# A vision-transformer tower on eight cores: the first pair of images worked image by image up to its scores, with other PSUM slots and another order of steps

## What was changed

The first pair is handled image by image up to its scores. Its x comes in two loads, one for each image, and the second is issued behind the weights of the attention and of the setup. Token product, transposes, norm, V and key-query product have versions for one image (`tok_image`, `h0_turn_image`, `image_stats`, `image_apply`, `rstd_image`, `turn_image`, `v_image`, `g_image` and the stores that go with them). The key-query products of one image, all heads, take one PSUM slot, where a pair took one slot for half of the heads; the list of slots is written out for all pairs. Semaphores that count pairs count one more (`nth`). The other pairs have the functions they had. The lists of all five engines are in another order from beginning to end. TensorE's list has 20 steps `(unread, 0)` in place of 28 and 24 steps `(unread, 1)` in place of 25; 13 stand ahead of the first token product in both.

```diff
@@ -312,29 +312,33 @@
             return slice(m * TOK + c * CH, m * TOK + (c + 1) * CH)
 
 
-        SLOTS = ["q0", "q1", "q2", "q3", "q4", "q5", "g0", "q6", "g1", "q7"]
-
-        def slot_of(kind, j, k):
-
-            return len(SLOTS) * (j - (kind == "g")) + SLOTS.index(f"{kind}{k}")
+        def nth(j, m=1):
+
+            return m if j == 0 else j + 1
+
+        SLOTS = [("image", 0, 0), ("q", 0, 0), ("q", 0, 1), ("q", 0, 2), ("image", 0, 1), ("q", 0, 3), ("q", 0, 4),
+                 ("q", 0, 5), ("g", 1, 0), ("q", 0, 6), ("g", 1, 1), ("q", 0, 7)]
+        for j in range(1, NP):
+            SLOTS += [("q", j, k) for k in range(6)]
+            if j + 1 < NP:
+                SLOTS += [("g", j + 1, 0), ("q", j, 6), ("g", j + 1, 1), ("q", j, 7)]
+            else:
+                SLOTS += [("q", j, 6), ("q", j, 7)]
 
         def slot_banks(kind, j, k):
 
-            return (2, 3) if slot_of(kind, j, k) % 2 == 0 else (4, 5)
+            return (2, 3) if SLOTS.index((kind, j, k)) % 2 == 0 else (4, 5)
 
         def free_slot(eng, kind, j, k):
 
-            s = slot_of(kind, j, k) - 2
-            while s >= -len(SLOTS):
-                n, what = s // len(SLOTS), SLOTS[s % len(SLOTS)]
-                before = n + (what[0] == "g")
-                if 0 <= before < NP:
-                    if what[0] == "g":
-                        eng.wait_ge(S["g_kept"], 4 * before + 2 * int(what[1]) + 2)
-                    else:
-                        eng.wait_ge(S["exp_done"], 16 * before + 2 * int(what[1]) + 2)
-                    return
-                s -= 2
+            s = SLOTS.index((kind, j, k)) - 2
+            if s < 0:
+                return
+            what, i, n = SLOTS[s]
+            if what == "q":
+                eng.wait_ge(S["exp_done"], 16 * i + 2 * n + 2)
+            else:
+                eng.wait_ge(S["g_kept"], 4 * i + 2 * n + 2)
 
         def load_block(eng, name):
 
-            def first_x(j, part):
-
-                thirds = ((0, 2, S["x_first"]), (2, 4, S["x_second"]), (4, PX_STEPS, x_ld[0]))
-                q0, q1, loaded = thirds[part] if j == 0 else (0, PX_STEPS, x_ld[j % 2])
-                sp.dma_start(x_px[j % 2][:, :, q0:q1, :], a["x"][j, :, :, q0:q1, :]).then_inc(loaded, 16)
+            def first_x(j, m):
+
+                if j == 0:
+                    sp.dma_start(x_px[0][:, m, :, :], a["x"][0, :, m, :, :]).then_inc((S["x_first"], x_ld[0])[m], 16)
+                else:
+                    sp.dma_start(x_px[j % 2][:, :, :, :], a["x"][j]).then_inc(x_ld[j % 2], 16)
+            def write_image_v(m):
+
+                sp.wait_ge(S["v_stored"], m + 1)
+                sp.dma_start(v_dram[0, m], v_lin[m * C:(m + 1) * C, :]).then_inc(S["v_image" if m else "v_written"], 16)
-                    (load, "tok"), (first_x, 0, 0), (first_x, 0, 1), (first_x, 0, 2), (load, "attn"), (load, "setup"),
-                    (first_x, 1, 0), (write_v, 0), (next_x, 2), (read_v, 0, 0), (write_v, 1), (read_v, 0, 1),
-                    (write_ctx, 0, 0), (next_x, 3), (write_ctx, 0, 1), (read_v, 1, 0), (load, "experts"), (read_v, 1, 1),
...
+                    (load, "tok"), (first_x, 0, 0), (load, "attn"), (load, "setup"), (first_x, 0, 1), (first_x, 1, 0),
+                    (next_x, 2), (write_image_v, 0), (write_image_v, 1), (read_v, 0, 0), (write_v, 1), (write_ctx, 0, 0),
+                    (read_v, 0, 1), (next_x, 3), (write_ctx, 0, 1), (load, "experts"), (read_v, 1, 0), (read_ctx, 0, 0),
...
+            def rstd_image(m):
+
+                pool.wait_ge(S["stat_a"], STATS["a"] * (m + 1))
+                nc.gpsimd.tensor_tensor(rstd["a"][0][:, m::2], ve["a"][0][:, m::2], half[:, m::2],
+                                        ALU.pow).then_inc(S["pow_a"], 1)
...
+            def tok_image(m):
+
+                if m == 0:
+                    pe.wait_ge(S["w_tok"], 16)
+                    pe.wait_ge(S["x_first"], 16)
+                else:
+                    pe.wait_ge(x_ld[0], 16)
+                    pe.wait_ge(S["xt_stored"], 1)
+                for q in range(PX_STEPS):
+                    last = mm(bank[0][m * C:(m + 1) * C, 0:TOK], w_tok[:, q, :], x_px[0][:, m, q, :],
+                              start=(q == 0), stop=(q == PX_STEPS - 1))
+                last.then_inc(S["tok_ready"], 1)
+
             def tok_part(j, q0, q1):
 
                 if q0 == 0:
-                    if j == 0:
-                        pe.wait_ge(S["w_tok"], 16)
-                        pe.wait_ge(S["x_first"], 16)
-                    else:
-                        pe.wait_ge(x_ld[j % 2], 16 * (j // 2 + 1))
-                    at_least(pe, S["v_stored"], j)
+                    pe.wait_ge(x_ld[j % 2], 16 * (j // 2 + 1))
+                    at_least(pe, S["v_stored"], nth(j - 1) + 1)
                     at_least(pe, S["wo_added"], j - WO_AFTER)
-                if j == 0 and q0 == 2:
-                    pe.wait_ge(S["x_second"], 16)
-                if j == 0 and q1 == PX_STEPS:
-                    pe.wait_ge(x_ld[0], 16)
                 for q in range(q0, q1):
...
+            def h0_turn_image(m):
+
+                pe.wait_ge(S["tok_stored"], m + 1)
+                r = slice(m * C, (m + 1) * C)
+                for c in range(2):
+                    g = 2 * c + m
+                    last = nc.tensor.transpose(bank[0][0:CH, 256 + g * C:256 + (g + 1) * C],
+                                               h_t[0][r, c * CH:(c + 1) * CH], ident[r, r])
+                last.then_inc(S["h0_ready"], 1)
...
+            def v_image(m):
+
+                pe.wait_ge(S["xt_stored"], m + 1)
+                r = slice(m * C, (m + 1) * C)
+                mm(bank[0][r, 0:TOK], wv_t[r, :], x_a[0][r, m * TOK:(m + 1) * TOK]).then_inc(S["v_ready"], 1)
...
+            def g_image(m):
+
+                pe.wait_ge(S["xt_stored"], m + 1)
+                needs("a")
+                free_slot(pe, "image", 0, m)
+                for k in range(2):
+                    for odd, b in enumerate(slot_banks("image", 0, m)):
+                        r = slice(odd * C, (odd + 1) * C)
+                        last = mm(bank[b][:, k * TOK:(k + 1) * TOK], a_w[r, k, :], x_a[0][r, m * TOK:(m + 1) * TOK])
+                        if k == 1:
+                            last.then_inc(S["g_ready"], 1)
...
-                pe.wait_ge(S["g_kept"], 4 * j + 2 * hh + 2)
+                pe.wait_ge(S["g_kept"], 4 * j + 2 * hh + 2 if j else 2 * m + 2)
                 free_slot(pe, "q", j, q)
...
+            def turn_image(m):
+
+                pe.wait_ge(S["ln_a"], m + 1)
+                for g in (m, 2 + m):
+                    last = nc.tensor.transpose(bank[0][:, g_cols(g)], y_a[:, g, :, :].rearrange("p k c -> p (k c)"),
+                                               ident[0:CH, 0:CH])
+                last.then_inc(S["xt_ready"], 1)
...
-                    (unread, 0), (unread, 0), (unread, 0), (unread, 0), (unread, 0), (tok_part, 0, 0, 2), (unread, 0),
-                    (unread, 0), (unread, 0), (unread, 0), (unread, 0), (unread, 0), (tok_part, 0, 2, 4),
-                    (tok_part, 0, 4, 6), (unread, 0), (h0_turn, 0), (unread, 0), (unread, 0), (unread, 0), (unread, 0),
-                    (unread, 0), (setup_a,), (setup_biases,), (unread, 0), (unread, 0), (turn_a, 0), (unread, 0),
-                    (setup_wqk,), (g_mm, 0, 0), (v_mm, 0), (setup_kqv,), (g_mm, 0, 1), (tok_part, 1, 0, 2), (setup_u, 0),
-                    (scores, 0, 0), (scores, 0, 1), (tok_part, 1, 2, 4), (tok_part, 1, 4, 6), (setup_u, 1),
-                    (turn_probs, 0, 0, 0), (turn_probs, 0, 0, 1), (scores, 0, 2), (scores, 0, 3), (setup_u, 2),
...
+                    (unread, 0), (unread, 0), (unread, 0), (unread, 0), (unread, 0), (tok_image, 0), (unread, 0),
+                    (h0_turn_image, 0), (unread, 0), (unread, 0), (unread, 0), (setup_a,), (unread, 0), (unread, 0),
+                    (turn_image, 0), (unread, 0), (v_image, 0), (g_image, 0), (tok_image, 1), (setup_biases,),
+                    (h0_turn_image, 1), (scores, 0, 0), (scores, 0, 1), (setup_wqk,), (turn_image, 1),
+                    (turn_probs, 0, 0, 0), (turn_probs, 0, 0, 1), (scores, 0, 2), (v_image, 1), (setup_kqv,),
+                    (tok_part, 1, 0, 2), (tok_part, 1, 2, 4), (tok_part, 1, 4, 6), (setup_u, 0), (turn_probs, 0, 0, 2),
+                    (h0_turn, 1), (turn_probs, 0, 0, 3), (setup_u, 1), (scores, 0, 3), (g_image, 1), (setup_u, 2),
+                    (turn_probs, 0, 1, 0), (turn_probs, 0, 1, 1), (setup_u, 3), (scores, 0, 4), (turn_a, 1),
+                    (turn_probs, 0, 1, 2), (scores, 0, 5), (weigh_v, 0, 0), (v_mm, 1), (g_mm, 1, 0), (scores, 0, 6),
...
+            def store_image_g(m, odd):
+
+                act.wait_ge(S["g_ready"], 2 * m + odd + 1)
+                src = bank[slot_banks("image", 0, m)[odd]][:, 0:PAIR].rearrange("p (k t) -> p k t", k=2)
```

(131 more changed lines are left out.)

303 lines of the change are left out of this document (116 added, 187 removed).

## What the kernel has to compute

```python
h = einsum('bnk,ek->bne', patches(x), W) + b               # tokens: 768 -> 64
n = layernorm(h)                                           # "a"
q = einsum('bsc,oc->bso', n, Wq)                           # 8 heads of 64
k = einsum('bsc,oc->bos', n, Wk)
v = einsum('bsc,oc->bos', n, Wv).reshape(b, s, KD)         # (64, 196) re-read as (196, 64)
attn = softmax(einsum('bhsd,bdt->bhst', q, k) * scale)
ctx = einsum('bhst,btd->bhsd', attn, v).transpose(0, 2, 1, 3).reshape(b, H * KD, s)
h = h + einsum('bcp,oc->bop', ctx, Wo).transpose(0, 2, 1)
h = h + moe_ffn(layernorm(h))                              # 8 experts, top 2
h = h + linear_attention_block(layernorm(h))               # layer 2: attention and MLP
h = h + routed_ffn(layernorm(h))                           # MLP on the 97 best tokens
```

## The kernel as it stood

| | us |
|---|---|
| median of 3 runs | 240.11 (240.1 to 240.94) |
| profiled execution, own time | 240.62 |
| its span on the slowest core (cores: 237.5 to 238.8) | 238.8 |
| TensorE busy | 232.6 (97%) |
| VectorE busy | 168.1 (70%) |
| ScalarE busy | 151.3 (63%) |
| GpSimd busy | 66.9 (28%) |
| TensorE's share of the chain that ended last | 90% |

### One profiled run, no edit

One profiled execution on the slowest core, in us unless ns is written; L12 is line 12 of the kernel. 1 busy time (PEld: TensorE's weight loads), 2 busy tenths in 40 slices (PEclk: granted clock), 3 DMA queues, 4 the chain that ended last, 5 costly groups with the idle time before them and its releaser, 6 DMA issues.

```text
span 238.8 us, 5292 instructions; the slowest of 8 cores (237.5 to 238.8 us)
## 1 busy us (share of the span) xinstructions
PE 232.6 (97%) x1846; PEld 174.0 (73%) x1846; DVE 168.1 (70%) x581; ACT 151.3 (63%) x462; POOL 66.9 (28%) x96
## 2 busy tenths in 40 slices
PE   7999999999999999999999989999999999999995
PEld 7886766667676666666757668669769759888994
DVE  0043797596779878986894645959876888897755
ACT  2003787777769875897455566576758854683950
POOL 6010010010010000299030042392284273534440
PEclk9999999999999999999999999999999999999999
DMA  6952600857711611413144727015024000000001
GB/s 132 306 200 53 174 5 21 220 152 230 213 46 38 160 46 42 118 50 101 45 127 111 142 61 137 0 8 133 1 40 101 0 0 3 1 3 0 17 4 50
DMA packets 12954, 19.65 MB, mean 82 GB/s; under 512 B 2488, under 2 KB 10336, under 8 KB 12416
## 3 DMA queue, kind: packets, MB, share of 16 engines
q1 hardware_dynamic: 12928, 19.31, 31.5%
HBM read 15.25 MB, written 4.06 MB: 81 GB/s over the span
## 4 chain that ended last, share of the span: by engine, by line
PE 90%; DMA 5%; DVE 3%; issue 1%; ACT 1%; SPq 0%; DVEq 0%; ACTq 0%
PE bank L545 70%; PE bank L687 10%; PE bank L635 3%; DMA x_px<-comb_scratch 3%; PE bank L711 3%; DMA comb_scratch<-comb_t 2%; PE bank L941 1%; PE bank L820 1%; PE bank L767 0%; DVE x_px L1555 0%; PE bank L627 0%; DVE x3b L1265 0%; DVE x L1265 0%; PE bank L840 0%; DVE ctx_sb L1265 0%
## 5 line engine op out<-in xcount | busy, mean ns | idle before, releaser
L1076 ACT ACTIVATE prob<-bank,nmax 98x196 f32<-98x196 f32 x128 | 52.8, 432 | 9.9 <-DVE nmax L1391 8.3
L1391 DVE TENSOR_REDUCE nmax<-bank 98x2 f32<-98x392 f32 x64 | 33.7, 555 | 8.1 <-PE bank L545 8.0
L687 PE MATMUL bank<-pack_tok,prob 98*98 98x98 f32 x256 | 28.9, 252 | 0.2
L545 PE MATMUL bank<-x_a,g_sb 64*98 64x196 f32 x256 | 28.0, 343 | 0.1
L687 PEld LDWEIGHTS bank<-pack_tok,prob 98*98 98x98 f32 x256 | 22.2, 127 | 7.9 <-issue 5.6
L1076 ACT ACTIVATION_READ_ACCUMULATOR prob<-bank,nmax 98x1 f32 x128 | 27.4, 214 | 0.0
L545 PEld LDWEIGHTS bank<-x_a,g_sb 64*98 64x98 f32 x256 | 19.1, 161 | 9.2 <-issue 8.3
L545 PE MATMUL bank<-prob_t,v_tok 98*64 98x392 f32 x128 | 24.4, 500 | 0.3 <-DVE ctx_sb L1265 0.2
L545 PE MATMUL bank<-x_in,w_hi 128*128 128x392 f32 x64 | 24.4, 382 | 0.1
L1130 ACT ACTIVATE hid<-bank,pack_late 128x392 f32<-128x392 f32 x32 | 17.0, 583 | 8.4 <-PE bank L545 8.3
L545 PE MATMUL bank<-x_in,w_lo 128*128 128x392 f32 x64 | 21.7, 340 | 0.0
(11 more groups left out here) (212 smaller groups left out, 495.6 us busy)
## 6 DMA issues: line engine op xcount, KB each, us to landing
x_px<-in_x_dram SPq DMA_DIRECT2D x3, 1176.0 KB, 8.3
ctx_scratch<-ctx_sb SPq DMA_DIRECT2D x16, 196.0 KB
ctx_r<-ctx_scratch SPq DMA_DIRECT2D x8, 392.0 KB, 3.8
x_px<-comb_scratch SPq DMA_DIRECT2D x4, 392.0 KB, 6.3
g_sb<-comb_scratch SPq DMA_DIRECT2D x4, 392.0 KB, 5.9
pack_experts<-in_experts_dram SPq DMA_DIRECT2D x1, 1536.0 KB, 9.0
x_px<-in_x_dram SPq DMA_DIRECT2D x3, 392.0 KB, 6.0
pack_setup<-in_setup_dram SPq DMA_DIRECT2D x1, 645.0 KB, 9.6
```

The costliest lines, as they stand in the source:

```text
L545: return nc.tensor.matmul(o, l, r, start=start, stop=stop)
L687: last = nc.tensor.transpose(bank[PT_BANK[t % 2]][0:CH, q * CH:(q + 1) * CH], p[:, 4 * hh + q, tc * CH:(tc + 1) * CH], ident[0:CH, 0:CH])
L1076: last = nc.scalar.activation(prob[c][0:CH, n * TOK:(n + 1) * TOK], bank[b][0:CH, i * TOK:(i + 1) * TOK], ACT.Exp, bias=nmax[c][:, n:n + 1 ...
L1391: V.tensor_reduce(nmax[c][:, n:n + 3:2], bank[slot_banks("q", j, s // 2)[k % 2]][0:CH, 0:PAIR].rearrange("p (n t) -> p n t", n=2), AX_X, A ...
```

## Forecast, written ahead of the run

TensorE was taken as the bound, busy for 232.6 of 238.8 us. Terms of -3.3 (fillers), +2.3 (products, transposes), +0.4 (waiting) and -0.7 (reorder) gave -1.3 us, from 240.1 to 238.8 us, range 236.8 to 241.0.

## On the chip

Run time went up by 3.2%.

| | before | after |
|---|---|---|
| median, us | 240.21 | 248.39 |
| ratio | 1 | 1.0316 (1.0286 to 1.0346) |
| profiled execution, own time | 240.62 | 248.64 |
| its span on the slowest core | 238.8 | 246.8 |
| TensorE busy on the slowest core | 232.6 | 236.6 |

The account below looks back on a forecast made before the run.

Parts of the forecast that it names:

- 0.4 us for these waits: Second norm chain, covered only by the first scores and some setup: 0.4 us of new TensorE waiting allowed.
- the reorder would bring 0.7 us: Later stages: the new order may also move idle time there; 0.7 us credited, with little certainty.
- the 2.8 us that were counted as idle in the last 9 us: Kernel's end: 2.8 us of idle time, listed with 0.54 us in 120 to 140 and 0.92 in 140 to 160.
- The strongest way to the other side: Softmax buffers or last stage: rewritten order makes TensorE wait 3 us, about 241.8 us; slower by over 0.5% given 0.21.
- nine filler steps are worth 3.3 us: Stand-in matmuls on `hid`: eight early steps and one late go, at 0.37 us each, saving 3.3 us.
- one image at a time loses the pairing of the array's halves, 2.0 us: First pair's token product: 24 records without alternating images take 4.4 us in place of 2.43, 2.0 us more.
- the early part gains 0.3 us: Start up to the scores: removed early fillers against added products, transposes and waiting, a net gain of 0.3 us.
- products and transposes +2.3: First pair: token product 2.0 us more, split V product and two more transposes about 0.3 us, together 2.3 us.

## Afterwards

### Why the prediction was wrong

**Main cause.** The kernel took 248.39 us in place of 240.2 because the new order makes TensorE wait at two places, and on some cores the clock then falls to half for 6.8 us, which costs that core about 3.4 us beside the wait. With both holes closed (one read in SyncE's list moved back ahead of a write, two filler matmuls put in) it took 243.2 us, and no core fell: waits and falls are 5.2 of the 8.2 us. The other 3.0 us come from the rest of the change, the new order and the work for one image at a time, and were not taken apart.

**That no fall of the clock was counted.** The forecast priced fillers as time to be saved and waits at their own length. TensorE had hardly waited before: from its first token product on its longest wait over all cores was 0.95 us, at 141 us, with a clock of 1.00 behind it, so nothing in that profile priced a longer hole. The fall is what a hole may cost beside its length: at 22 to 23 us two waits of 0.31 and 0.25 us, right behind narrow work (a token product on half of the array's columns, setup matmuls of 1 and 32 columns), were followed on two of eight cores by half clock. The forecast had allowed 0.4 us for these waits, and they took 0.56: the size was nearly right, the price wrong. All eight cores had these two waits, and what picks the cores that fall is open. With that step of SyncE's list moved back and a filler in each of these two holes no core fell in four executions; with the step moved back and no filler some core fell in three of four. This doesn't tell the holes from the narrow work ahead of them, since a filler changes both. The Trainium skill (TensorE: Matmul & The Clock Gate, Part 1) says that activity releases a throttle, with 1.2 and 2.4 GHz as the levels; the trace agrees, with 0.50 and 1.00 as the only levels on record.

**That the reorder would bring 0.7 us.** This was the step that failed most plainly: the idle time of the later stages was taken as something that the new order might shorten, and no row showed that it would. Of the 2.8 us that were counted as idle in the last 9 us, 2.6 lay behind the last matmul. Idle time grew instead: on every core the stretch from the first expert matmul to the last matmul became 2.0 us longer or more, and the time behind the last matmul went from 2.5 to 2.9 us (core 0). What the new order did is to be seen in SyncE's list. The last pair's attention output is read back in two transfers of 392 KB. The first one, ready when half of the pair is done, had gone out 3.6 us ahead of the write of the last chunk, and was put behind it. Both then shared the queue with each other and with 784 KB of gate weights; the second one took 8.1 us in place of 3.9 from issue to landing, and TensorE waited 0.95 to 3.11 us for it in the output projection. In the kernel after, the cores that waited 2.58 us or more there then fell to half clock. With the read alone moved back the kernel took 245.49 us, 2.9 us less, and neither this wait nor a late fall was left. The kernel before with this step alone moved took 241.79 us (ratio 1.0055, 1.0024 to 1.0086), with waits up to 2.16 us and no fall in the profiled execution; so the moved read brings the wait in either kernel.

**The strongest way to the other side** was named as waits of TensorE in the softmax's buffers or in the last stage, 3 us in sum and 241.8 us. The side was right. The place was right in a small part: waits of 0.52 and 0.39 us for norms in layer 2 are of this kind, but no wait in the softmax stage was over 0.25 us, and the longest was for a DMA. The size was too small, as it left the clock out.

**That nine filler steps are worth 3.3 us.** Eight early fillers and one late one were to go. A step (two records) was priced at 0.37 us from 12 records in 2.22 us, of which about 0.16 us is the end of the last record, which overlaps the next instruction, and 0.1 us a longer first record. Start to start a step is 0.33 us; the eight early ones took 2.5 us, so the nine about 2.8 (an estimate). The term was 0.5 us too large.

**That one image at a time loses the pairing of the array's halves, 2.0 us.** This held, with 1.9 us. In the kernel after, on core 1, 12 records for one image take as long as 24 for a pair:

```profile
16.44 2.21 PE L564 MATMUL bank<-x_px,pack_tok 128*64 128x196 f32 x12
...
25.94 2.21 PE L564 MATMUL bank<-x_px,pack_tok 128*64 128x196 f32 x24
```

The token products of all pairs rose from 8.9 to 10.7 us, by 1.9 (core 0, start to start). The Trainium skill (TensorEngine Tiling (Array Packing), Theoretical Speedup) has up to twice the speed for a dimension of 64 or less when tiles run together; the trace agrees, with 2.21 us for 12 records of one image and for 24 of a pair.

**That the early part gains 0.3 us.** This is the sum of the forecast's early terms (eight fillers -3.0, products and transposes +2.3, waiting +0.4). Measured, it lost: from the first token matmul to the first expert matmul all cores without a fall took 120.3 us against 119.9. The fillers that went (-2.5) were eaten by the token product (+1.9), the V products (+0.5) and waits (+0.6); the steps between differ by tenths either way. The scores came 4.4 us earlier (19.4 against 23.75 us on core 1) and the first transposes of the probabilities 4.1 us earlier (23.0 against 27.1 us), but nothing of it was left at the first expert matmul (128.7 against 128.1 us): TensorE is busy almost throughout, so an earlier start of the softmax only moves the order of its work.

**The 3.0 us that stay without any fall.** On core 0 with both holes closed the three stretches (first token matmul to first expert matmul, from there to the last matmul, end) are 0.4, 1.5 and 0.4 us longer than before (120.3, 108.6 and 2.9 us against 119.9, 107.1 and 2.5). Waits in the late part make 1.0 us of that (1.3 against 0.35 us), among them 0.52 and 0.39 us for norms in layer 2. With both holes closed and every list from the first expert matmul on in the order of before, the kernel took 242.23 us, so that order accounts for 1.0 us; the mixture had a wait of 1.19 us of its own, so it may be more, which no run shows. How the other 2 us divide is open.

### What to carry to other kernels

Where one engine is the bound at 97%, a reordering can gain little but the work that it takes away, and it can lose at each hole that it opens; so go through every list for transfers that now stand behind a later wait, the DMA issuer's first, and count the bytes that then land together. Price a new hole in TensorE's work with the clock: its own length, and here a chance of 3.4 us more. With eight cores and the slowest one counting, a mended place may show nothing while another still trips some core: the fillers gave nothing with the late read (248.39 us with and without them), and 2.3 us once the read was moved back (243.2 in place of 245.49).

### What was not expected of the hardware

- Half clock came for 6.8 us on cores of the same program one by one, in places 115 us apart, and on every core of the profile once at most (the end of the kernel aside). On one core, with the fillers in and the read late, it lasted 3.4 us. Which cores fall changes between executions: with the read moved back cores 0 and 1 fell in one execution, 2 and 6 in the next, and none in a third.
- Two waits of 0.31 and 0.25 us were followed by a fall on two of eight cores, while a wait of 2.16 us in the kernel before with the late read was followed by none on its core. So the length of a wait does not tell across places; that the narrow work ahead of the short ones matters is a guess, which no run here tests alone. At the last output projection the length did sort the profiled cores: all seven that waited 2.29 to 3.25 us fell, and none that waited 2.23 us or less.
- One 392 KB transfer took 3.9 or 8.1 us from issue to landing, by what was issued within 3 us of it. Moving the one read in the kernel before did the same, 4.1 and 7.8 us.
